# Expert 0's rows gathered by one-hot products on TensorE, and its second layer ahead of expert 1

### Which function is being tuned?

```python
h = _layernorm(x) * (1 + cb) + sb
tokens = h.reshape(-1, 256)                       # 1024 tokens
router_probs = softmax(tokens @ gate_w)
top_w, top_idx = top_k(router_probs, 2)
top_w = top_w / sum(top_w)
for e in range(8):
    hmid = gelu(tokens @ w1[e] + b1[e])           # 256 -> 1024
    out_e = hmid @ w2[e] + b2[e]                  # 1024 -> 256
    combined = combined + cw[:, e:e + 1] * out_e
x = x + gb * (combined + h)
```

### What was edited?

Expert 0's x no longer passes through DRAM. Token rows are split into `h2h` (ScalarE) and `h2l` (GpSimd); VectorE builds `picks`, one column per slot of expert 0 with a one where a token has that slot; TensorE multiplies, 16 products of 320 columns for each half. The first half's products stand before the second half's normalised blocks in TensorE's order, and the 16 `stay_busy` products at the end are gone. Expert 0's second layer comes before expert 1's first. The `rest` operations are spread out, the second half's behind expert 0's `own_lo`, and ScalarE and VectorE take their work in a new order.

```diff
 # TensorE
             stay_busy(("busy", 1), w1_hi[0].rearrange("p k n -> p (k n)"), 6)
+            def gather(hf):
+                pe.wait_ge(h2h_done, hf + 1)
+                pe.wait_ge(h2l_done, 2 * (hf + 1))
...
+                for j in range(TH):
+                    pe.wait_ge(picks_done, hf * TH + j + 1)
+                    for dt in range(KD):
+                        for w in (h2h, h2l):
+                            ins = nc.tensor.matmul(bank[4 + dt][:, 0:CAP], w[:, j, dt * P:(dt + 1) * P], picks[:, j, :],
+                                                   start=(hf == 0 and j == 0 and w is h2h), stop=(hf == NH - 1 and j == TH - 1 and w is h2l))
...
+            gather(0)
             xhat2_blocks(1)
             logits(1)
             to_tokens("h2t", 1, hT)
             places(1)
             turn_weights(1)
+            gather(1)
             second_biases(1)
-            stay_busy(("busy", 2), w1_hi[0].rearrange("p k n -> p (k n)"), 16)
...
-                turn(0)
-                for e in range(-1, E):
+                def turn_next(e):
+                    pe.wait_ge(xe_in[e % 2], 32 * ((e + 1) // 2))
+                    turn(e % 2)
+                first_layer(0)
+                second_layer(0, slot_tiles[:-1])
+                turn_next(1)
+                second_layer(0, slot_tiles[-1:])
+                first_layer(1)
+                turn_next(2)
+                for e in range(1, E):
                     if e + 1 < E:
                         first_layer(e + 1)
                     if e + 2 < E:
-                        pe.wait_ge(xe_in[e % 2], 32 * ((e + 2) // 2 + 1))
-                        turn(e % 2)
-                    if e >= 0:
-                        second_layer(e)
+                        turn_next(e + 2)
+                    second_layer(e)
 # ScalarE
+            def split_h2(hf):
...
+                nc.scalar.activation(h2h[:], h2_rows[:, ts, 0:D], ACT.Copy).then_inc(h2h_done, 1)
             w2_hi_of(0)
             keep_weights(0)
+            split_h2(0)
...
             keep_h2(1)
+            split_h2(1)
             keep_weights(1)
-            keep_biases(1)
             w1_hi_of(1)
...
                 x_hi(0)
+                act.wait_ge(rest_done, TT // 4)
                 for e in range(-1, E - 1):
...
                     own_hi_of(e + 1, KE - 1)
+                    if e < 0:
+                        keep_biases(1)
+                        w1_hi_of(2)
                     if e + 2 < E:
                         x_hi(e + 2)
                     if e >= 0:
-                        if e + 2 < E:
+                        if e >= 1 and e + 2 < E:
                             w1_hi_of(e + 2)
                         w2_hi_of(e + 1)
 # VectorE
+            def pick(hf):
...
+                    nc.vector.tensor_scalar(picks[:, j, :], places_1[:], rt[:, 7, t, 0:1], None, ALU.is_equal).then_inc(picks_done, 1)
...
             x2_of(1)
+            pick(0)
             ln_stats(x2_tiles(1))
             second_norm(1)
+            rest(0, 0)
             modulate("xh2", 1, CB, SB)
+            rest(0, 1)
             centre(1)
             choose(1)
             slots(1)
+            pick(1)
...
                 x_lo(0)
+                w2_lo_of(0)
+                for f in range(KE):
+                    own_lo_of(0, f)
+                rest(1, 0)
+                rest(1, 1)
                 w1_lo_of(1)
-                for e in range(-1, E):
+                keep_y(0, 0)
+                keep_y(0, 1)
+                w1_lo_of(2)
+                x_lo(1)
+                keep_y(0, 2)
+                for f in range(KE):
+                    own_lo_of(1, f)
+                x_lo(2)
+                w2_lo_of(1)
+                for e in range(1, E):
 # GpSimd
+            def low_of_h2(hf):
...
+                    lo(h2l[:, 2 * p:2 * p + 2, :], h2_rows[:, t:t + 2, 0:D], h2h[:, 2 * p:2 * p + 2, :], h2l_done)
+            low_of_h2(0)
             to_experts(0)
+            low_of_h2(1)
             to_experts(1)
 # DMA queue of SyncE
                 for hf in range(NH):
                     sp.wait_ge(a_scattered[hf], 16 * TH)
-                load_x(0)
                 for hf in range(NH):
                     sp.wait_ge(b_scattered[hf], 16 * TH)
                 load_x(1)
+                load_x(0)
                 sp.wait_ge(rest_done, TT // 2)
                 sp.dma_start(out_view, x2_tok[:]).then_inc(base_in, 16)
...
                     if e + 3 < E:
-                        sp.wait_ge(filled[b5], turned + e + 2)
+                        sp.wait_ge(filled[b5], turned + e + 1)
                         load_x(e + 3)
                         sp.wait_ge(w1_lo_done, e + 3)
                         load_w1(e + 3)
```

More of the change, by code:

```diff
@@ L23, in __init__ @@
     def __init__(self):
-        self.filled, self.drained, self.at, self.next = [0] * 8, [0] * 8, {}, 0
+        self.filled, self.drained, self.at, self.next, self.held = [0] * 8, [0] * 8, {}, 0, ()
     def take(self, key, drains=1, bank=None):
         b = self.next if bank is None else bank
+        while bank is None and b in self.held:
+            b = (b + 1) % 8
         self.next = (b + 1) % 8
@@ L166, in adaln_block @@
     order.take(("busy", 1), drains=0)
+    for dt in range(KD):
+        order.take(("x0", dt), drains=0, bank=4 + dt)
+    order.held = (4, 5)
     take_xh2(1)
@@ L171, in adaln_block @@
     order.take(("cwT", 1))
-    take_biases(1)
-    order.take(("busy", 2), drains=0)
+    for p in range(2):
+        order.take(("b2", 1, p), bank=6 + p)
     for j in range(4):
@@ L288, in adaln_block @@
         xhat2 = at("xhat2", o_t + 10 * HB, [TH, D])
-        biases = at("biases", o_r1, [TT, D])
+        biases_of = [at("biases0", o_r1, [TH, D]), at("biases1", o_r1 + 33 * 1024, [TH, D])]
+        picks = at("picks", o_r1 + 28 * 1024, [TH, CAP], F32R)
+        h2h, h2l = at("h2h", o_r1 + 33 * 1024, [TH, D], F32R), at("h2l", o_r1 + 20 * 1024, [TH, D], F32R)
+        places_1 = at("places_1", o_t + 6 * HB, [CAP])
         g_hi = at("g_hi", o_r1, [KE, T], F32R)
@@ L383, in adaln_block @@
         g_free, acc_turn = sem("g_free"), sem("acc_turn")
+        picks_done, h2h_done, h2l_done, count_done, count_in = sem("picks_done"), sem("h2h_done"), sem("h2l_done"), sem("count_done"), sem("count_in")
         bias_done, gb_bounded, gbb_in = sem("bias_done"), sem("gb_bounded"), sem("gbb_in")
@@ L470, in load_x @@
                 def load_x(e):
-                    a, b = rows_of(x_rows[:, 0:D], e, T)
-                    sp.dma_start(xe_tok[e % 2][:, 0:ST - 1, :], a).then_inc(xe_in[e % 2], 16)
-                    sp.dma_start(xe_tok[e % 2][0:LAST, ST - 1:ST, :], b).then_inc(xe_in[e % 2], 16)
+                    if e:
+                        a, b = rows_of(x_rows[:, 0:D], e, T)
+                        sp.dma_start(xe_tok[e % 2][:, 0:ST - 1, :], a).then_inc(xe_in[e % 2], 16)
+                        sp.dma_start(xe_tok[e % 2][0:LAST, ST - 1:ST, :], b).then_inc(xe_in[e % 2], 16)
                     a, b = rows_of(x_rows[:, D:DX], e, T)
@@ L783, in _ @@
             stay_busy(("busy", 1), w1_hi[0].rearrange("p k n -> p (k n)"), 6)
+            def gather(hf):
+                pe.wait_ge(h2h_done, hf + 1)
+                pe.wait_ge(h2l_done, 2 * (hf + 1))
+                if hf == 0:
+                    for dt in range(KD):
+                        begin(("x0", dt))
+                for j in range(TH):
+                    pe.wait_ge(picks_done, hf * TH + j + 1)
+                    for dt in range(KD):
+                        for w in (h2h, h2l):
+                            ins = nc.tensor.matmul(bank[4 + dt][:, 0:CAP], w[:, j, dt * P:(dt + 1) * P], picks[:, j, :],
+                                                   start=(hf == 0 and j == 0 and w is h2h), stop=(hf == NH - 1 and j == TH - 1 and w is h2l))
+                        if hf == NH - 1 and j == TH - 1:
+                            end(ins, 4 + dt)
+                        elif j == TH - 1 and dt == KD - 1:
+                            ins.then_inc(count_done, 1)
+            gather(0)
             xhat2_blocks(1)
@@ L841, in first_layer, with second_layer @@
                     end(ins, b)
-            def second_layer(e):
+            def second_layer(e, tiles=slot_tiles):
                 s = e % 2
@@ L847, in second_layer @@
                 pe.wait_ge(own_lo_done, (e + 1) * KE)
-                for k, n in slot_tiles:
+                for k, n in tiles:
                     b, _, need = order.at[("rest", 2 + k % 2)]
@@ L1035, in keep_biases @@
                     b, ps = full(("b2", hf, p))
-                    nc.scalar.activation(biases[:, hf * TH + 2 * p:hf * TH + 2 * p + 2, :], ps[:].rearrange("p (q d) -> p q d", q=2),
+                    nc.scalar.activation(biases_of[hf][:, 2 * p:2 * p + 2, :], ps[:].rearrange("p (q d) -> p q d", q=2),
                                          ACT.Copy).then_inc(drained[b], 1)
@@ L1065, in _ @@
             keep_h2(0)
```

(58 more changed lines are left out.)

### Where does the old version spend its time?

The page is one execution under the profiler, slowest core; times in us unless marked ns, Lnnn a source line. Parts: engine busy times, 40 slices in busy tenths (PEclk is TensorE's granted clock), DMA queues, the critical chain, the costliest instruction groups (busy, mean ns, idle before and its releaser), DMA issues.

```text
span 320.9 us, 4383 instructions
## 1 busy us (share of the span) xinstructions
PE 280.1 (87%) x1620; PEld 236.4 (74%) x1620; DVE 187.5 (58%) x378; ACT 177.3 (55%) x282; POOL 114.7 (36%) x97
## 2 busy tenths in 40 slices
PE   0799999849998998869777979999999999999990
PEld 0685546247686886746555979999999999999890
DVE  4766719739554286185594676666575757574410
ACT  5167589753596049152322869393939393939100
POOL 6000000000324034117045800828383746565652
PEclk9999999967999999995757999999999999999996
DMA  7950000000008573402014883766657583717132
GB/s 233 387 175 2 0 1 0 0 0 2 0 0 283 169 180 61 152 0 102 34 53 129 242 264 99 216 172 212 176 177 211 151 238 134 213 17 199 16 44 29
DMA packets 32725, 38.25 MB, mean 119 GB/s; under 512 B 7988, under 2 KB 28332, under 8 KB 32684
## 3 DMA queue, kind: packets, MB, share of 16 engines
q1 hardware_dynamic: 26816, 29.90, 29.8%
q0 software_dynamic: 4928, 7.44, 10.4%
q10 hardware_dynamic: 956, 0.59, 0.6%
HBM read 31.96 MB, written 8.90 MB: 127 GB/s over the span
## 4 chain that ended last, share of the span: by engine, by line
PE 68%; ACT 8%; DVE 7%; DMA 6%; POOL 4%; issue 3%; POOLq 1%; ACTq 0%; SPq 0%; DVEq 0%
PE bank L855 18%; PE bank L840 16%; PE bank L547 14%; PE bank L606 8%; PE bank L558 3%; DMA a_col<-in_L_attn_a_param 2%; PE bank L826 2%; POOL out_x L1676 2%; PE bank L566 2%; PE bank L539 1%; DVE u L1282 1%; DMA out_x<-y_tok,meta 1%; POOL v_lo L1624 1%; PE bank L697 1%; PE bank L751 1%
## 5 line engine op out<-in xcount | busy, mean ns | idle before, releaser
L1676 POOL DMA_INDIRECT out_x<-y_tok,meta x24 | 51.5, 2148 | 55.1 <-DVE y_tok L1548 47.6
L855 PE MATMUL bank<-w_hi,own_hi 128*128 128x256 f32 (+1 forms) x192 | 54.6, 284 | 0.7 <-DVE y_tok L1548 0.7
L855 PE MATMUL bank<-w_lo,own_hi 128*128 128x256 f32 (+1 forms) x192 | 53.9, 281 | 0.0
L855 PE MATMUL bank<-w_hi,own_lo 128*128 128x256 f32 (+1 forms) x192 | 53.9, 281 | 0.0
L1119 ACT ACTIVATE own_raw<-bank,b1c 128x320 f32<-128x320 f32 x64 | 33.8, 528 | 35.9 <-PE bank L840 35.9
L1537 DVE TENSOR_TENSOR own_lo<-own_raw,own_hi 128x320 fp32r<-128x320 f32 x64 | 30.8, 492 | 33.8 <-ACT own_hi L1125 33.8
L840 PE MATMUL bank<-xe_hi,w_hi 128*128 128x320 f32 x128 | 39.7, 310 | 3.2 <-DVE xe_lo L1533 3.2
L840 PE MATMUL bank<-xe_lo,w_hi 128*128 128x320 f32 x128 | 39.6, 309 | 0.0
L840 PE MATMUL bank<-xe_hi,w_lo 128*128 128x320 f32 x128 | 39.6, 309 | 0.0
L855 PEld LDWEIGHTS bank<-w_hi,own_hi 128*128 128x128 f32 (+1 forms) x192 | 33.1, 172 | 1.3 <-issue 0.9
L855 PEld LDWEIGHTS bank<-w_lo,own_hi 128*128 128x128 f32 (+1 forms) x192 | 33.1, 172 | 0.0
(11 more groups left out here) (203 smaller groups left out, 558.9 us busy)
## 6 DMA issues: line engine op xcount, KB each, us to landing
e_raw<-in_L_ffn_w SPq DMA_DIRECT2D x16, 1024.0 KB, 6.8
x_rows<-in_L_attn_x SPq DMA_DIRECT2D x1, 2560.0 KB
xe_tok<-x_rows SPq DMA_DIRECT2D x8, 256.0 KB, 6.4
raw_m<-in_L_attn_up_W SPq DMA_DIRECT2D x2, 768.0 KB, 9.8
x_tok<-in_L_attn_x SPq DMA_DIRECT2D x2, 512.0 KB, 5.1
out_x<-x_tok SPq DMA_DIRECT2D x1, 1024.0 KB, 5.8
wmod<-in_L_wmod SPq DMA_DIRECT2D x1, 768.0 KB, 12.2
raw_m<-in_L_attn_down_W SPq DMA_DIRECT2D x1, 768.0 KB, 12.9
```

Of the source, the lines that this page charges most:

```text
L855: ins = nc.tensor.matmul(bank[b][0:n, 0:D], l, r, start=(c == 0 and t == 0), stop=(c == KE - 1 and t == 2))
L1676: nc.gpsimd.indirect_dma_start(out_rows, bass.IndirectOffsetOnAxis(ap=ids[0:n, e, k, E:E + 1], axis=0), y_tok[e % 2][0:n, k, :], None, com ...
```

### What were the times without the change?

| | before |
|---|---|
| profiled execution, its own time | 322.59 us |
| its span in the profile | 320.9 us |
| TensorE products, busy | 280.1 us (87%) |
| VectorE, ScalarE, GpSimd busy | 187.5, 177.3, 114.7 us |
| chain that ended last, share of TensorE | 68% |
| the same, second layer (L855) and first layer (L840) | 18% and 16% |
| granted TensorE clock, 162 to 171 us | 0.50 |
| granted TensorE clock, 171 to 174 us | 0.74 |
| granted TensorE clock, 174 to 196 us | 1.00 |

### Faster or slower?

Change in run time: +4.5%.

The changed kernel took 337.87 us, the median of ten (336.24 to 338.67), against 323.35 us for the kernel before on the same chips: a ratio of 1.0448, 95% interval 1.0415 to 1.0480. It is 4.5% slower.

What follows compares the result with a forecast made beforehand. The prediction took TensorE to bound the kernel from expert 0 on, with a new chain of waits ahead of expert 1. It summed 321.9 - 2 + 12.3 + 2 to near 333.5 us, range 326 to 339.

Steps and rivals of the forecast that it cites:

- From expert 0's start to expert 1's: Chain from expert 0's first layer through own_lo, rest, w1 splits and load to x_lo: about 29 us, expert 1 near 204 us.
- From expert 1 to expert 2: Between their first layers: 10.4 us, from 7.0 of products, 1.0 of turn and 2.4 of split; expert 2 near 214 us.
- That the w1 load alone holds expert 1: Ahead of expert 1's first layer: expert 2's w1 load, taken before expert 1's x, delays its start to near 204 us.
- Routing later by about 4 us: Before expert 0: the first sixteen gather products precede the second half's normalised blocks on TensorE, so routing slips about 4 us.
- Expert 0 near 175 us, 2 us earlier: Expert 0's first layer, after the gather and biases: starts near 175 us instead of 177.00, only 2 us earlier.
- 2 us for the clock: TensorE idles some 8 us before expert 1 and may return at half clock: another 2 us as the likeliest.
- the longer way from there to expert 2: From expert 0's first layer to expert 2's, by the new chain through expert 1: 12.3 us added in the sum.

### Why the time rose, and why the forecast of it held

The change gathers expert 0's x on TensorE and puts its second layer ahead of expert 1. It made the kernel 4.5% slower (337.87 against 323.35 us). The forecast was 333.5 us in a range of 326 to 339, so the time lies near the top of the range.

**Main cause, shown.** The new order puts two waits ahead of expert 1's first layer, which starts at 207.7 us instead of 187.2, while expert 0 starts at the same 177 us. One: ScalarE splits expert 2's w1 before expert 1's x, and that w1 is loaded late. Two: TensorE does expert 0's last tile before expert 1, and needs a bank that is emptied only when GpSimd has gathered the output scales. With both taken away the kernel took 327.34 us (ratio 1.010 to the kernel before); with the first alone taken away 337.76 us, with the second alone 338.60 us. So the two together hold about 3.5 of the 4.5%, and neither can be read from a run that removes one. The run without both also moved the w1 split behind expert 1's activations; how much of the 3.5% hangs on that was not measured.

**The parts do not add up, and that is part of the cause.** The gather in the old order took 326.40 us (0.7% over before, interval 0.1 to 1.4), the new order without the gather 329.13 us (1.7%, interval 1.0 to 2.4). Together they would give 2.4%, measured are 4.5%. The traces show what differs. With both, two rest steps of VectorE stand between expert 0's own_lo and the low part of expert 1's w1, and the w1 load is issued at 194.5 us and lands after 7.86 us; with the order alone it is issued at 188.2 us and lands after 5.59 us. With both, GpSimd's last scatter ends at 183.0 us and its first gather of scales starts at 190.6 us; with the order alone, 173.6 and 175.7 us, and nothing waits for the scales.

**Why the scales are late: read from the trace, not tried.** Besides the later scatter, the changed kernel loads expert 0's routing columns behind the scatters of both slots of a token and behind expert 1's loads, at 186.7 us, and GpSimd waits 7.6 us for them. The kernel before loaded them once the scatters of the first slot had landed, 2.4 us after the last of them on GpSimd. By that figure they could have been issued near 178.5 us, and the gathers could have started when GpSimd's scatter ended at 183.0 us (an estimate). No run put that load back.

**From expert 0's start to expert 1's: the forecast said 29 us, measured 30.8, and one link was another.** The forecast was a chain: up to the last low part of expert 0's hidden layer, own_lo (9 us, measured 9.3), two rest steps (4.1, measured 4.2), the low part of expert 1's w1 (2.3), the load of expert 2's w1 (7.4 and its issue, measured 7.86), and its two splits and the low part of x (5.2, measured 5.3 with the gaps). The link that it had wrong is the third. The load did not wait last for the low part, which ended at 192.6 us. It waited in SyncE's queue, behind the base store, released by the last rest step, and four more issues: 4.1 us, to 194.5 us, for the 2.3 and some 1 us of issue in the forecast's sum. The rest of the 1.8 us missing is spread over the other links, 0.5 of it in the load. From expert 1 to expert 2 the forecast said 10.4, measured 10.2.

**That the w1 load alone holds expert 1: this step failed.** The forecast had no wait for the scales. It did no harm to the number, as the load ended last by about 1 us, which is luck; but it would have misled whoever set out to mend the kernel: putting x ahead of w1 moved expert 1 only from 207.7 to 206.5 us.

**Routing later by about 4 us: too small.** The slots of the second half were written 7.5 us later (170.4 against 162.9 us at their end). The first sixteen products took 3.1 us, less than the 4.0 forecast, and the transposes behind them gave back 0.4 us as they ran at full clock. About 1.9 us are two small VectorE operations at 1.16 and 1.11 us each, slowed while GpSimd subtracts the low part; a run that held that subtraction back had them at 0.17 and 0.19 us. Another 1.1 us is a VectorE update of the second half's residual, 1.94 for 0.88 us, in a stretch in which GpSimd subtracts too; that one was not tried by itself. About 1.0 us was there already when the first half's slots were written, before the splits and the products, and 0.8 us is the rest step moved ahead of the second half's logits.

**Expert 0 near 175 us, 2 us earlier: measured 176.93, 0.1 us earlier.** The later routing ate the gain. Routing slipped by 3.5 us more than forecast and expert 0 by only 1.9, as TensorE came back to full clock near 174 us: the biases' eight products took 1.92 us, not 3.78 as before.

**2 us for the clock: right in size, wrong in place.** The forecast had TensorE come back at half clock for expert 1. Expert 1's products ran at full clock, behind the late tile, whose first products had run at half. Expert 2's took 8.80 us for 7.04: they began at full clock after a wait of 1.9 us, fell to half near 218.7 us and were back near 222 us.

**The sum.** The forecast's terms, 321.9 - 2 + 12.3 + 2, give 334.2 and not 333.5 us. In the profiled execution the three terms (expert 0's start, the longer way from there to expert 2, the clock) came out as -0.1, +13.8 and +1.8, together 15.5 us for 12.3: expert 0's start gave 1.9 us of the shortfall and the way from there to expert 2 another 1.5, and the clock took 0.2 off. Between the medians the rise was 14.5 us.

### What carries over to other kernels?

When work is moved ahead of a stage, list everything that stage waits for, on every engine, and find the time of each; the chain of waits shows only the last, and a second one 1 us behind it makes every single repair look useless. A load that refills a buffer is timed by whoever frees the buffer: an engine that takes the next load's split before the current input's split ties the current stage to that whole round trip. It can stand in the issuing queue as well: here a store that waited for other work and four more issues stood ahead of it for 1.9 us after the buffer was free. The gather that saved a trip through DRAM saved nothing here: its own work and what moved with it delayed the routing by 7.5 us, and expert 0 started 0.1 us earlier.

### What did the runs show of the hardware?

A VectorE operation of 32 elements per partition took 1.16 us instead of 0.17 us, and four of 320 elements took 3.19 us instead of 1.27 us, while GpSimd ran a 128x512 subtraction in SBUF. The Trainium skill, page "SBUF — State Buffer", section "Who interferes with whom", says that VectorE and GpSimd share a pair of ports, held for a whole instruction, and that a VectorE operation with two SBUF inputs or in a two-port mode then blocks; these numbers agree with it, for a tensor_scalar and for a tensor_tensor.

The clock fell after some short waits. TensorE idled 2.4 us between expert 0's first and second layer in the changed kernel, and the granted clock was 1.00 from 184 to 188 us and 0.57 from 188 to 192 us, while it was busy without a gap. The windows of the changed kernel (busy us of PE, PEld, DVE, ACT, POOL, then granted clock, DMA share, GB/s):

```profile
184.00:188.00 4.00, 1.64 (x14) 1.51 (x13) 3.37 (x7) 2.67 (x7) 0.00 (x0) 1.00 0.36 90
188.00:192.00 4.00, 4.00 (x23) 4.00 (x22) 3.93 (x5) 0.00 (x0) 1.39 (x1) 0.57 0.20 56
196.00:200.00 4.00, 0.00 (x0) 0.00 (x0) 0.00 (x0) 0.00 (x0) 2.83 (x3) 0.79 0.89 233
200.00:204.00 4.00, 1.61 (x8) 1.64 (x9) 0.88 (x2) 1.61 (x1) 0.94 (x1) 0.50 1.03 327
```

The drop near 188 us shows 1.5 us after the idle time, in the middle of busy work, so its cost can fall on other products than those that had waited. It does not follow from the length of the wait alone: after 1.9 us of idle time in the changed kernel (before 217.86 us) the granted clock went down to 0.50 from 220 to 222 us, and after 1.9 us in the kernel before (before 187.19 us) it stayed at 1.00 up to 196 us. The Trainium skill, page "TensorE: Matmul & The Clock Gate", Part 1, says that throttled is the default state and that activity releases it; the fall from 0.79 to 0.50 over the idle stretch of 196 to 204 us agrees.
